# Value sets of ScalarE's groups ahead of the next scores in TensorE's step loop

**Profile.** How to read it: one execution, slowest core, us unless ns; L and a number is a source line. 1 busy time by engine, 2 the same in 40 slices (tenths; PEclk the granted TensorE clock), 3 DMA queues, 4 the chain that set the end, 5 groups by cost and what they waited for, 6 DMA issues and landing times.

```text
span 922.6 us, 16517 instructions
## 1 busy us (share of the span) xinstructions
PE 855.9 (93%) x6216; PEld 216.6 (23%) x6216; DVE 779.1 (84%) x982; ACT 819.0 (89%) x945; POOL 84.8 (9%) x117
## 2 busy tenths in 40 slices
PE   5499999999999999999999999999999999997677
PEld 4322211111111111111111111111111111125376
DVE  7569889899989998999899989999899989943445
ACT  5399999999999999999999999999999999980233
POOL 2343190000000000000000000000000000000325
PEclk9599999999999999999999999999999999996779
DMA  7672235500252000000530000000000000005230
GB/s 189 215 211 78 63 72 87 137 2 1 33 64 34 1 1 2 1 1 7 67 55 1 1 2 1 1 1 1 1 1 2 1 1 2 1 2 179 73 96 18
DMA packets 38986, 39.29 MB, mean 43 GB/s; under 512 B 5018, under 2 KB 34621, under 8 KB 38324
## 3 DMA queue, kind: packets, MB, share of 16 engines
q1 hardware_dynamic: 37748, 36.18, 17.0%
q0 software_dynamic: 864, 1.59, 0.5%
q10 hardware_dynamic: 288, 0.39, 0.1%
HBM read 27.47 MB, written 10.77 MB: 41 GB/s over the span
## 4 chain that ended last, share of the span: by engine, by line
PE 75%; ACT 12%; issue 5%; SPq 2%; DVE 2%; DMA 1%; POOL 1%; ACTq 1%; POOLq 0%; DVEq 0%
PE O L787 39%; PE S L730 25%; ACT work L1021 11%; PE O L730 4%; PE S L987 2%; PE S L996 1%; SPq L456 1%; PE O L834 1%; PE O L864 1%; POOL slot_rows L692 1%; PE S L920 1%; DMA k_parts<-work 1%; ACTq L425 0%; PE O L710 0%; SPq L446 0%
## 5 line engine op out<-in xcount | busy, mean ns | idle before, releaser
L1021 ACT ACTIVATE work<-S 128x1024 f32<-128x1024 f32 x844 | 776.1, 1097 | 9.9 <-PE S L730 8.8
L787 PE MATMUL O<-work,vres 128*9 128x512 f32 x3432 | 456.1, 595 | 0.0
L730 PE MATMUL S<-qst,kst 51*128 51x512 bf16 x1672 | 305.9, 385 | 14.2 <-ACT work L1021 0.5
L730 PEld LDWEIGHTS S<-qst,kst 51*128 51x128 bf16 x1672 | 73.8, 93 | 477.8 <-ACT work L1021 474.1
L1164 DVE TENSOR_SCALAR scratch<-O 128x512 int32<-128x512 f32 x138 | 95.2, 690 | 29.5 <-PE O L730 26.1
L1186 DVE SCALAR_TENSOR_TENSOR scratch<-scratch 128x1024 f32<-128x1024 f32 x92 | 112.9, 1227 | 0.0
L1191 DVE SCALAR_TENSOR_TENSOR scratch<-scratch 128x1024 f32<-128x1024 f32 x92 | 112.8, 1226 | 0.0
L1196 DVE SCALAR_TENSOR_TENSOR scratch<-scratch 128x1024 f32<-128x1024 f32 x92 | 112.0, 1217 | 0.0
L1202 DVE SCALAR_TENSOR_TENSOR scratch<-scratch 128x1024 f32<-128x1024 f32 x69 | 84.0, 1218 | 0.0
L787 PEld LDWEIGHTS O<-work,vres 128*9 128x9 f32 x3432 | 53.8, 88 | 117.9 <-issue 88.6
L730 PE MATMUL O<-qst,kst 51*128 51x512 bf16 x184 | 69.2, 376 | 1.1 <-DVE rest L1212 1.1
(11 more groups left out here) (180 smaller groups left out, 420.9 us busy)
## 6 DMA issues: line engine op xcount, KB each, us to landing
kst<-k_parts SPq DMA_DIRECT2D x36, 236.0 KB
k_parts<-work SPq DMA_DIRECT2D x14, 384.0 KB, 3.2
kst<-in_L_ffn_w_dram SPq DMA_DIRECT2D x16, 256.0 KB, 4.5
kst<-in_ctx_dram SPq DMA_DIRECT2D x5, 640.0 KB, 8.1
work<-in_ctx_dram SPq DMA_DIRECT2D x6, 512.0 KB, 5.2
kst<-k_parts SPq DMA_DIRECT2D x72, 32.0 KB
slot_rows<-blank SPq DMA_DIRECT2D x15, 129.0 KB, 7.1
vres<-slot_rows SPq DMA_DIRECT2D x5, 387.0 KB, 5.6
```

Of the source, the lines that this page charges most:

```text
L730: return nc.tensor.matmul(S[:, bank, :] if bank < S_SLOTS * TAKE else O[:, 1, :], kst[r, 2 * (g % 2) + j // 2, t * P:(t + 1) * P], qst[r, ...
L787: return nc.tensor.matmul(O[32 * j:32 * j + D + 1, 0, :], v, p, start=start, stop=stop, tile_position=(0, 32 * j))
L1021: nc.scalar.activation(probs[:, p0:p0 + count, :], S[:, s0:s0 + count, :], ACT.Exp).then_inc(exp_done, 1)
```

**Timings so far.**

| what | before |
|---|---|
| median of three runs | 926.22 us (924.29 to 926.66) |
| the profiled execution's own time | 924.44 us |
| its span in the trace | 922.6 us |
| mean granted TensorE clock | 0.968 |
| PE busy | 855.9 us (93%) |
| ScalarE (ACT) busy | 819.0 us (89%) |
| VectorE (DVE) busy | 779.1 us (84%) |
| ACT busy from 100 to 440 us | 338.07 of 340 us |
| PE busy from 100 to 440 us | 334.10 of 340 us |

**Computes.**

```python
def attention(x, context):                    # x: layer-normed, 1024 x 128
    q, k, v = split_heads(x @ w_qkv.T)        # 16 heads, 8 wide
    k = concatenate([context_k, k]); v = concatenate([context_v, v])   # 7428 keys
    attn = softmax(q * 8 ** -0.5 @ k.T)       # 16 x 1024 x 7428
    return (attn @ v) @ w_proj.T + b_proj
x = x + tanh(g_xattn) * attention(layernorm(x), context)
x = x + tanh(g_ffn) * moe(layernorm(x))       # top-1 of 8 experts, exact GELU
```

**Patch.** In each step of PE's loop the call that does the value set of ScalarE's groups moves from behind the scores and the score halves to the head of the step. No instruction is added or dropped, and the order on the other engines stays.

```diff
             for step in range(STEPS_ALL):
+                if step in LUT_VALUES_AT:
+                    lut_values(*LUT_VALUES_AT[step])
                 if step < LUT_ALL:
                     scores(step)
                 if base == 0 and step in BLOCK_AT:
...
                 if step in SECOND_HEAD_AT:
                     poly_score(SECOND_HEAD_AT[step], 1)
-                if step in LUT_VALUES_AT:
-                    lut_values(*LUT_VALUES_AT[step])
                 if step in POLY_VALUES_AT:
                     poly_values(POLY_VALUES_AT[step])
```

**After the run.** The edit cost 2.7% of the run time.

| what | before | after |
|---|---|---|
| median | 926.44 us (924.29 to 926.97, 4 runs) | 951.28 us (950.89 to 951.92, 4 runs) |
| ratio, 95% interval | | 1.0273 (1.0255 to 1.0291) |
| span of the profiled execution | 922.6 us | 949.3 us |
| mean granted TensorE clock | 0.968 | 0.964 |
| PE busy | 855.9 us | 856.3 us |

The change made the kernel slower by 24.8 us. PE and DVE do the same work; the time between the first and the last attention exponential grew from 780.5 us (44.95 to 825.5) to 806.7 us (45.8 to 852.5), by 26.2 us, which is the whole growth of the span but for half a microsecond. (The profiled spans differ by 26.7 us and the medians by 24.8, since the profiled execution of the kernel before took 924.44 us, less than its median.)

The account below looks back on a forecast made before the run. The prediction took attention to be bound by ScalarE (ACT). It summed 21.6 us at 46 polynomial value sets and 3.5 us at seven unit starts to 25 us (951 us), took about four fifths, and predicted 946 us, range 934 to 954.

Parts of the forecast that it names:

- ScalarE sets the pace: Attention as a whole: bound by ScalarE's exponentials, 844 starting every 0.92 us, with only 8.8 us waiting for scores.
- A plain step: Step without a polynomial value set: scores ready at 1.46 us, wanted at 1.66, so slack 0.20 and nothing lost.
- A polynomial value set costs 0.47 us: Steps where VectorE's groups' value set falls: scores late by 0.17 plus 0.37, 0.54 us instead of 0.07.
- 46 equal places and seven unit starts of 0.5 us: Loss over the kernel: 0.47 us at 46 polynomial value sets, 21.6 us, plus 3.5 us at unit starts; 25 us.
- Taking four fifths of the sum: Discount on the 25 us total, as some loss may overlap in steps tight to a tenth; gives 946 us.
- The other side: Rival: three score slots absorb later scores everywhere, earlier value sets cut unit-start waits; 924 us; chance 0.04 faster by over 0.3%.
- VectorE's later score halves: Rival from the experiments: later score halves for VectorE's groups hold VectorE back, most of the 25 us; no chance given.

**Why the prediction was right, and by how much its parts were off.**

**The cause.** The change made the kernel slower by 24.8 us (926.44 to 951.28) because TensorE delivers scores too late for ScalarE wherever a value set of VectorE's groups (a polynomial value set) is near. With the value set of ScalarE's groups ahead of the scores, such a place has three value sets of 0.97 us and only two score pairs ahead of the scores that ScalarE wants next. In mid-unit this costs 0.50 us each time: 16 exponentials took 15.23 us instead of 14.73. With the change, but the polynomial value sets cut to 16 of their 512 columns, the kernel took 927.55 us beside 926.02, so most of the loss, an estimated 20 us or more, needs both the order and polynomial value sets of full width.

**ScalarE sets the pace: right.** Undisturbed, its exponentials ended every 0.917 us, before and after, and what each late pair of scores cost it is what the kernel lost; the time that it sat idle for scores rose from 8.8 to 20.2 us. TensorE's busy time stayed, 855.9 and 856.3 us, and told nothing of the 25 us. The Trainium skill, "Trainium Kernel Development and Optimization", section "Performance Expectations", calls matmul busy time a bad metric for how close a kernel is to roofline, because matmuls are pipelined; this pair of traces agrees in so far as the number did not move.

**A plain step, one with no polynomial value set near, has 0.20 us of slack and loses nothing: right, but fewer steps are plain than the working took.** With narrow polynomial sets and all value sets first, 16 exponentials in mid-unit took 14.67 us, 0.917 each. Their records last 1.22 us where those of late exponentials last 1.02; that they can start 0.2 us before the rate asks for it fits the slack of 0.20. But with values first in only the 301 steps taken as plain, the kernel took 930.42 us, 4.4 above before. The second value set behind a polynomial one was among them: it cost 0.38 us a unit at step 16, behind the polynomial set of step 13, and 0.06 at each of four places in mid-unit.

**A polynomial value set costs 0.47 us (0.54 less 0.07): right in mid-unit, where 0.50 was measured.** The prediction placed PE's work at 0, 0.97, 1.29, 2.26, 2.58 and 3.55 us from the release, and ScalarE's start at 4.04. The trace has 0, 0.98, 1.30, 2.27, 2.59 and 3.57, and 4.06 (404.37 less 400.31). The exponentials there ended 0.17 and 0.38 us late (0.17 and 0.37 forecast), and 0.07 late before (0.07 forecast). Its two halves were tried apart. Values first only in the steps that hold a polynomial set lost 0.12 us a time (0.10 forecast) and took 930.62 us. Values first only in the step after lost 0.38 a time (0.37 forecast) and took 940.70 us beside 926.05; this half alone is 14.7 us and the largest part of the loss.

**46 equal places and seven unit starts of 0.5 us: the sum right, the split only roughly.** 21.6 and 3.5 us made 25 us, to 951, which was measured. The 46 places are not alike: in nine of them (step 13 of seven units and two in the first unit) no value set of ScalarE's groups stands in the step of the polynomial one. In the changed kernel a unit is 3.51 us longer, 2.5 of it from five polynomial sets of 0.50; the other 1.0 belongs to the unit start and the polynomial set of step 13, for which the prediction had 0.97 (0.47 and 0.5). The first unit, with four polynomial sets, took 102.8 us instead of 101.6, 1.2 more, where four times 0.47 makes 1.9. These small misses offset one another, which is luck. With values first only at the unit starts the kernel took 933.77 us beside 926.05, 1.18 us a unit and more than 0.5; part of that is not paid again when the steps around are changed too.

**Taking four fifths of the sum: not needed.** The likeliest time was given as 946 us because tenths might overlap. At the polynomial sets in mid-unit the two halves added up, and the full sum of 951 was met. The discount had no row behind it.

**The other side, 924 us by three slots absorbing all and earlier copies: did not come.** Three slots absorb one value set of 0.97 us, not a second before the next scores. Nor did the waits at the unit starts shrink: over seven of them the weight loads of the value sets waited 3.5 us for VectorE's copy, 3.0 before.

**VectorE's later score halves: not the cause.** Its waits for score halves into `scratch` rose from 21.1 to 40.7 us. But with narrow polynomial value sets and every step in the order of the changed kernel, they were 23.4 us and the kernel took 927.55. And values first only after polynomial sets, which touches no step that holds a score half, cost 14.7 us. Outside the unit starts the traces show no wait of TensorE for VectorE at all.

What stays open is how the 1.0 us around each unit start comes about. In the changed kernel the matmuls of a score half wait there 0.36 us for VectorE to take the half before, and the value matmuls 0.2 us for its copy of the sums (2.5 and 1.5 us over seven unit starts; neither wait is in the trace before). The rest may be PE's own backlog; that was not tried.

**What to carry to other kernels.**

Where one engine feeds the pacing engine through a ring of slots, compute for each step when the slot's content is wanted and when it is ready, and do it for the crowded steps too: here plain steps had slack of 0.2 us and the loss came from the crowded steps around 46 places, the second value set behind each included. If two pieces of work on the feeding engine wait for the same event, issue first the one that the pacing engine needs, and let the other follow. Two delays in a row at one place added up (0.12 and 0.38 made 0.50). Losses measured by changing the steps in parts do not always add up (4.44 us a unit from four parts, 3.51 together), so the parts show which steps matter more surely than how much each is worth.

**What was unexpected.**

Value sets and polynomial value sets parted by scores cost 0.11 us more than side by side: the scores behind both came 2.16 us after the release before (404.01 to 406.17) and 2.27 after (400.31 to 402.58), with the same work. This small term is nearly the whole 0.12 us that values first cost in the steps with a polynomial value set.
